# Eight-core attention and mixing kernel: chunk 0's turned queries in their own buffer, its stores split up among others, and one operand of the q sums in PSUM

### Which function is being tuned?

```python
def _L0_conv_ref(x, qkv_w, conv_w, conv_b, gamma, beta):
    qkv = jnp.einsum('oc,bchw->bohw', qkv_w, x).reshape(B, 3, HEADS, DIM_HEAD, N)
    q, k, v = (qkv[:, 0], qkv[:, 1], qkv[:, 2])
    q = jax.nn.softmax(q, axis=-2) * scale
    k = jax.nn.softmax(k, axis=-1)
    v = v / N
    context = jnp.einsum('bhdn,bhen->bhde', k, v)
    out = jnp.einsum('bhde,bhen->bhdn', context, q)
    out = out.reshape(B, HEADS * DIM_HEAD, H, W)
    y = jnp.einsum('oc,bchw->bohw', conv_w, out) + conv_b[None, :, None, None]
    mean = jnp.mean(y, axis=(2, 3), keepdims=True)
    var = jnp.var(y, axis=(2, 3), keepdims=True)
    y = (y - mean) * jax.lax.rsqrt(var + EPS)
    return y * gamma[None, :, None, None] + beta[None, :, None, None]
...
# layer 0, on x of shape (8, 256, 128, 128); _gn is a group norm with 32 groups
x = x + _L0_conv_ref(_gn(x), L0_conv_qkv_w, L0_conv_conv_w, L0_conv_conv_b, L0_conv_gamma, L0_conv_beta)
# layer 1: a 1x1 convolution with weights adapted to the image by its pooled channels
x = x + _L1_conv_ref(_gn(x), L1_conv_w_conv, L1_conv_w_se1, L1_conv_w_se_out)
```

### What does the change do?

The turned queries of chunk 0 go to `q_kept[:, 0, :]`, which nothing else uses until `copy_qT(NCH - 2)` at the end of the attention stage, in place of the first half of `qT`. Chunk 2's turn then waits for no store. The 16 transfers of chunk 0 are the same ones, counted on a semaphore of their own; four are issued in each of the loop's turns g = 1 to 4, behind the token load of that turn and, from g = 2, behind the four stores of chunk g - 1. The waits for chunk 0's stores move to the start of the query loads and to `copy_qT(NCH - 2)`. Apart from this `qs_most`, one column of an SBUF tile, becomes `ps_qs_most`, one column of PSUM; it is written by one VectorE instruction and read by the instruction that makes `mu`.

```diff
--- before.py
+++ after.py
@@ -98,7 +98,6 @@
         q_sb = work[:, 2 * T:4 * T].rearrange("p (u a d) -> p u a d", u=2, d=DH)
         q_tok = work[:, 2 * T:4 * T].rearrange("p (u t c) -> p u t c", u=2, t=NT)
         qT = work[:, 4 * T:6 * T].rearrange("p (u n) -> p u n", u=2)
-        qT_by_tile = [qT[:, u, :].rearrange("p (j t b) -> p t j b", t=NT, b=SQ) for u in range(2)]
         ws = sb("ws", [P, 2, NH, C], F32R)
         WS = ws[:, :, :, :]
         MThl = ws[:, :, :, :].rearrange("p s h c -> p (s h c)")[:, 0:2 * C].rearrange("p (s c) -> p s c", s=2)
@@ -106,6 +105,7 @@
         xhl = sb("xhl", [P, 2, 2, NH, T], F32R)
         qhl = sb("qhl", [P, 2, 2 * T], F32R)
         q_kept = sb("q_kept", [P, 2, T])
+        q_turned = [q_kept[:, 0, :] if g < PLAIN else qT[:, g % 2, :] for g in range(NCH - 2)]
         qhl_tok = qhl[:, :, :].rearrange("p u (t s c) -> p u t s c", t=NT, s=2)
         xt = sb("xt", [P, 2 * NT * S1C])
         xt_v = xt[:, :].rearrange("p (u t c) -> p u t c", u=2, t=NT)
@@ -145,7 +145,7 @@
         spread = pz[:, :].rearrange("p (h c) -> p h c", h=NH)
         z_diag = gram[:, HID:2 * HID]
         bn_rest = bn[:, :, :, :].rearrange("p h c s -> p (h c s)")[:, C:]
-        qs_last, qs_rows, qs_most = (bn_rest[:, n:n + 1] for n in range(3))
+        qs_last, qs_rows = (bn_rest[:, n:n + 1] for n in range(2))
         qinv = bn_rest[:, NCH:NCH + 2 * NT * HEADS].rearrange("p (u a) -> p u a", u=2)
         NADSQ, ADSQ, DEVSQ, MEANX = SVAR, D2, DEV, VAR1
@@ -189,9 +189,9 @@
         ps_S = [PS[:, 4 + (NCH - 1 - g) % 2, 0:S1C] for g in range(NCH - 1)] + [PS[:, 0, 0:S1C]]
         ps_gram, ps_qs = PS[:, 6, 0:2 * HID], PS[:, 1, 0:1]
-        def spilt(u, count):
-            return 16 * (P // SQ) * (count + (NT - 1 if u < PLAIN else 0))
+        def spilt(g):
+            return 16 * (P // SQ) * (g // 2 + 1 - (g % 2 < PLAIN))
         def by_tile(g, n):
@@ -200,6 +200,7 @@
         def tiles(g, n):
             return n if g < PLAIN else n.rearrange("p (t i b) -> p t i b", t=NT, b=SQ)
+        ps_qs_most = PS[:, 1, 8:9]
         ring = [PS[:, n, :] for n in (4, 5, 6, 7)]
         ps_sT, ps_ctx = [PS[:, 3, 0:P], PS[:, 2, 0:P]], PS[:, 7, 0:P]
         ps_mt, ps_gm = PS[:, 5, 0:C], PS[:, 3, 0:C]
@@ -240,7 +241,7 @@
         S_ps, acc_done, q_shift = (sem(n) for n in ("S_ps", "acc_done", "q_shift"))
         q_exp, q_inv, qn_ready, qh_ready, ql_ready = (sem(n) for n in ("q_exp", "q_inv", "qn_ready", "qh_ready", "ql_ready"))
         qT_ps, qT_sb, gram_ps = sem("qT_ps"), sem("qT_sb"), sem("gram_ps")
-        q_st = [sem(f"q_st{u}") for u in range(2)]
+        q_st, q_st_plain = [sem(f"q_st{u}") for u in range(2)], sem("q_st_plain")
         sT_ps, sT_act, sT_dve, ctx_ps, ctxm_ready, mt_ps = (
             sem(n) for n in ("sT_ps", "sT_act", "sT_dve", "ctx_ps", "ctxm_ready", "mt_ps"))
@@ -314,14 +315,18 @@
             def spill(g):
                 sp.wait_ge(qT_back, g + 1)
+                rows = q_dram[g].rearrange("(j a) (i n) -> i a j n", a=DH, n=P)
                 for i in range(P // SQ):
-                    src = qT[SQ * i:SQ * (i + 1), g % 2, :].rearrange("a (j n) -> a j n", n=P)
-                    if g < PLAIN:
-                        for t in range(NT):
-                            sp.dma_start(q_dram[g].rearrange("(j a) (t i b) -> i t a j b", a=DH, t=NT, b=SQ)[i, t],
-                                         src[:, :, SQ * t:SQ * (t + 1)]).then_inc(q_st[g % 2], 16)
-                    else:
-                        sp.dma_start(q_dram[g].rearrange("(j a) (i n) -> i a j n", a=DH, n=P)[i], src).then_inc(q_st[g % 2], 16)
+                    sp.dma_start(rows[i], q_turned[g][SQ * i:SQ * (i + 1), :].rearrange("a (j n) -> a j n", n=P))\
+                      .then_inc(q_st[g % 2], 16)
+            def spill_plain(i):
+                if i == 0:
+                    sp.wait_ge(qT_back, 1)
+                rows = q_dram[0].rearrange("(j a) (t i b) -> i t a j b", a=DH, t=NT, b=SQ)
+                src = q_turned[0][SQ * i:SQ * (i + 1), :].rearrange("a (j t b) -> a j t b", t=NT, b=SQ)
+                for t in range(NT):
+                    sp.dma_start(rows[i, t], src[:, :, t, :]).then_inc(q_st_plain, 16)
             def load_queries(n):
                 if n >= 6:
@@ -347,12 +352,15 @@
             sp.dma_start(se_dram, se_w[1][:, 0:J // 2, :]).then_inc(se_bounced, 16)
             for g in range(NCH - 2):
                 load_tokens(g + 2)
-                if g >= 1:
+                if g > PLAIN:
                     spill(g - 1)
+                if PLAIN <= g < PLAIN + P // SQ:
+                    spill_plain(g - PLAIN)
+            sp.wait_ge(q_st_plain, 16 * NT * (P // SQ))
             for u in range(2):
-                sp.wait_ge(q_st[u], spilt(u, NCH // 2 - 2))
+                sp.wait_ge(q_st[u], spilt(NCH - 6 + u))
             sp.wait_ge(qk_ps, NCH - 1)
             load_queries(0)
             sp.wait_ge(xl_ready, 2 * NCH - 5)
@@ -367,7 +375,7 @@
             sp.wait_ge(qT_ps, 2)
             load_queries(5)
             for u in range(2):
-                sp.wait_ge(q_st[u], spilt(u, NCH // 2 - 1))
+                sp.wait_ge(q_st[u], spilt(NCH - 4 + u))
             sp.wait_ge(se_bounced, 16)
             for n in range(6, PAIRS - 1):
                 load_queries(n)
@@ -587,6 +595,8 @@
             def copy_qT(g):
                 act.wait_ge(qT_ps, g - (NCH - 2) + 1)
+                if g == NCH - 2:
+                    act.wait_ge(q_st_plain, 16 * NT * (P // SQ))
                 if g == NCH - 1:
                     ins = sc.activation(q_kept[:, 1, :], ps_qT, ACT.Copy, accum_out=qs_last)
                 else:
@@ -1098,9 +1108,9 @@
             def transpose_q(g):
                 dve.wait_ge(qn_ready, g + 1)
-                if g >= 2:
-                    dve.wait_ge(q_st[g % 2], spilt(g % 2, g // 2))
-                v_.transpose(qT_by_tile[g % 2], q_tok[:, g % 2, :, :].rearrange("p t (j a) -> p t j a", a=DH)).then_inc(qT_back, 1)
+                if g >= PLAIN + 2:
+                    dve.wait_ge(q_st[g % 2], spilt(g - 2))
+                v_.transpose(q_turned[g].rearrange("p (j t b) -> p t j b", t=NT, b=SQ), q_tok[:, g % 2, :, :].rearrange("p t (j a) -> p t j a", a=DH)).then_inc(qT_back, 1)
             def sums_q(g):
                 u = g % 2
@@ -1163,10 +1173,10 @@
             dve.drain()
             dve.wait_ge(ctx_ps, 1)
             v_.scalar_tensor_tensor(ctxm[:, :], ps_ctx, sinv[:, 0:1], headmask[:, :], ALU.mult, ALU.mult).then_inc(ctxm_ready, 1)
-            v_.scalar_tensor_tensor(qs_most, ps_qs, 0.5, qs_rows, ALU.mult, ALU.add)
+            v_.scalar_tensor_tensor(ps_qs_most, ps_qs, 0.5, qs_rows, ALU.mult, ALU.add)
             dve.drain()
             dve.wait_ge(qT_sb, 2)
-            v_.scalar_tensor_tensor(mu[:, 0:1], qs_most, 1.0 / HEADS, qs_last, ALU.mult, ALU.add).then_inc(mu_ready, 1)
+            v_.scalar_tensor_tensor(mu[:, 0:1], ps_qs_most, 1.0 / HEADS, qs_last, ALU.mult, ALU.add).then_inc(mu_ready, 1)
             dve.drain()
             v_.tensor_scalar(mu[:, 1:2], mu[:, 0:1], -1.0 / N, None, ALU.mult)
             dve.drain()
```

### Where does the old version spend its time?

How to read it: one execution, slowest core, us unless ns; L and a number is a source line. 1 busy time by engine, 2 the same in 40 slices (tenths; PEclk the granted TensorE clock), 3 DMA queues, 4 the chain that set the end, 5 groups by cost and what they waited for, 6 DMA issues and landing times.

```text
span 396.1 us, 5932 instructions; the slowest of 8 cores (391.2 to 396.1 us)
## 1 busy us (share of the span) xinstructions
PE 332.8 (84%) x1999; PEld 291.8 (74%) x1999; DVE 309.4 (78%) x561; ACT 243.7 (62%) x433; POOL 244.0 (62%) x215
## 2 busy tenths in 40 slices
PE   0000069995999999999999998999999999999997
PEld 0000059884999999999999997788887888888885
DVE  3677776956799988988998887778893677777775
ACT  1000425883888889888888864789994344444441
POOL 3000012675899999999999975899993345445451
PEclk9999997996999999999999999999999999999999
DMA  7999969134455545455555449776570345445445
GB/s 201 323 340 346 333 199 242 60 77 127 118 161 159 157 139 135 140 151 161 160 160 142 133 140 263 242 266 227 159 160 2 146 172 213 192 180 213 182 191 212
DMA packets 51630, 72.50 MB, mean 183 GB/s; under 512 B 6288, under 2 KB 37904, under 8 KB 51344
## 3 DMA queue, kind: packets, MB, share of 16 engines
q1 hardware_dynamic: 51600, 72.12, 57.8%
HBM read 47.47 MB, written 25.69 MB: 185 GB/s over the span
## 4 chain that ended last, share of the span: by engine, by line
PE 76%; SPq 12%; DMA 5%; DVE 4%; POOL 1%; issue 1%; ACT 1%; DVEq 1%
PE PS L979 22%; PE PS L763 19%; PE PS L794 13%; PE PS L882 11%; SPq L302 8%; DMA x_sb<-x 4%; PE PS L802 3%; SPq L321 2%; PE PS L717 2%; SPq L306 1%; PE PS L771 1%; PE PS L746 1%; PE PS L956 1%; PE PS L775 1%; DVE bn L1039 1%
## 5 line engine op out<-in xcount | busy, mean ns | idle before, releaser
L763 PE MATMUL PS<-wqk,xhl 128*128 128x256 f32 x744 | 98.8, 288 | 0.0
L763 PEld LDWEIGHTS PS<-wqk,xhl 128*128 128x128 f32 x744 | 92.7, 191 | 0.2 <-issue 0.2
L979 PE MATMUL PS<-xhl,ws 128*128 128x512 f32 (+1 forms) x378 | 84.7, 386 | 0.0
L449 POOL TENSOR_TENSOR xhl<-work,xhl 128x512 fp32r<-128x512 f32 x59 | 76.3, 1293 | 7.3 <-ACT xhl L546 4.9
L979 PEld LDWEIGHTS PS<-xhl,ws 128*128 128x128 f32 x378 | 70.2, 188 | 14.3
L514 POOL TENSOR_TENSOR xhl<-x_sb,xhl 128x512 fp32r<-128x512 f32 x32 | 41.9, 1309 | 49.8 <-ACT xhl L695 45.4
L695 ACT ACTIVATE xhl<-x_sb 128x512 fp32r<-128x512 f32 x62 | 39.0, 632 | 45.1 <-PE PS L979 45.1
L794 PE MATMUL PS<-xt,work 128*128 128x258 f32 x256 | 65.7, 385 | 0.3 <-ACT work L569 0.3
L1239 DVE SCALAR_TENSOR_TENSOR x_sb<-PS,sm,x_sb 128x512 f32<-128x512 f32 (+1 forms) x65 | 46.0, 742 | 20.7 <-PE PS L979 20.6
L546 ACT ACTIVATE xhl<-x_sb,sm 128x512 fp32r<-128x512 f32 x63 | 44.8, 714 | 21.2 <-PE PS L763 11.9
L794 PEld LDWEIGHTS PS<-xt,work 128*128 128x128 f32 x256 | 44.7, 194 | 6.5 <-ACT work L569 0.5
(11 more groups left out here) (223 smaller groups left out, 582.1 us busy)
## 6 DMA issues: line engine op xcount, KB each, us to landing
xt<-x_tok SPq DMA_DIRECT2D x32, 512.0 KB, 4.2
x<-x_sb SPq DMA_DIRECT2D x31, 512.0 KB, 2.6
x_sb<-x SPq DMA_DIRECT2D x12, 1024.0 KB, 21.4
q_dram<-work SPq DMA_DIRECT2D x116, 64.0 KB, 3.0
work<-q_dram SPq DMA_DIRECT2D x8, 512.0 KB, 5.6
xt<-q_dram SPq DMA_DIRECT2D x6, 512.0 KB, 5.8
x_sb<-x SPq DMA_DIRECT2D x5, 512.0 KB, 19.4
work<-se_w SPq DMA_DIRECT2D x4, 512.0 KB, 7.4
```

The source lines that it names most:

```text
L449: gp.tensor_tensor(xhl[:, g % 2, 1, h, :], x_mid[:, h, :], xhl[:, g % 2, 0, h, :].bitcast(F32), ALU.subtract).then_inc(xl_ready, 1)
L763: last = mm(ps_qk[g % 2][:, t, :], xhl[:, g % 2, b, h, t * P:(t + 1) * P], wqk[:, a, h, :], start=(n == 0), stop=(n == len(PARTS) * NH - 1))
L979: last = mm(final(n, o, cols), WS[:, a, h, o * P:(o + 1) * P], parts[:, b, h, cols], start=(h == halves[0] and m == 0), stop=(h == halves[ ...
```

### What were the times without the change?

| what | measured |
|---|---|
| time, median of 3 runs | 397.5 us (396.97 to 397.75) |
| the profiled execution: own time / span of its slowest core | 397.85 us / 396.1 us |
| spans of the eight cores | 391.2 to 396.1 us |
| PE busy | 332.8 us, 84% of the span |
| DVE busy / ACT busy / POOL busy | 309.4 / 243.7 / 244.0 us |
| chain that ended last, share of the queue's lines 302, 321, 306 | 8%, 2%, 1% |
| granted clock in 85 to 90, 90 to 95, 95 to 100 and 100 to 105 us | 1.00, 0.70, 0.62, 1.00 |
| longest of the 16 store issues of line 321 in the chain | 2.89 us; the others mostly 0.43 us |
| the next chunk's four store issues (line 324) together / one issue of line 313 | 2.11 us / 0.55 us |
| the wait of line 1103 on core 1, the core with the shortest span | 3.7 us |

### What happened to the run time?

Change in run time: -1.7%.

The changed kernel takes 390.69 us, median of 4 runs, against 397.54 us before; the ratio is 0.983, with a 95% interval of 0.981 to 0.985. Three of the four runs took 390.64 to 390.75 us. One took 408.93 us, with two cores at a mean granted clock of about 0.92; such runs occur with every version of the kernel, and the ratios here leave them out, the medians do not. The profiled execution took 390.64 us; the span of its slowest core, now core 6, is 388.9 us, and the other cores lie between 386.4 and 388.6 us.

What follows compares the result with a forecast made beforehand. The prediction took TensorE to set the pace in the attention stage, with projections 5.3 us apart except around chunk 0's store. It summed 397.5 - 7.6 - 0.6 = 389.3 us, range 387.6 to 391.6.

Steps and rivals of the forecast that it cites:

- the store wait of chunk 0 with the slow clock behind it: Attention stage: VectorE's 5.60 us idle at chunk 2's turn and the lowered clock stretch two TensorE periods; removal gains 7.6 us.
- with a buffer of its own chunk 0 holds nobody up: Attention stage: reason given for the 7.6 us gain, that the wait and the slow clock behind it both go.
- The step on the operand: Where mixing weights are made: the one-column mu instruction falls from 1.31 to about 0.2 us, TensorE gains 0.6 us.
- The rival, a queue that falls behind in every turn: Store queue: turns of 7.4 us, three or four losing 2.1 us each, clock falls, near 399 us; slower given 0.04.

### Why was the prediction right, and what it missed?

- **The direction and most of the size were right: the measured gain is 6.85 us (397.54 to 390.69 us), 8.2 us were forecast.** The forecast took 7.6 us for the store wait of chunk 0 with the slow clock behind it, and 0.6 us for the instruction that makes mu. The main cause is that sixteen stores in one go no longer hold SyncE's queue for 10.3 us. In the kernel before, VectorE's turn of chunk 2 idled 5.60 us for the last of them, TensorE ran dry behind it, and the granted clock, which had been 1.00 (2.4 GHz), was 0.70 and 0.62 in the stretches from 90 to 95 and from 95 to 100 us; two periods of 5.32 us became 11.54 and 6.67 us, 7.6 us lost. With the change both periods are 5.32 us on all eight cores and the clock stays at 1.00 there. The sixteen stores also began late: chunk 0's queries were turned by 76.3 us, but a token load stood ahead of the stores in the queue and was issued only at 79.0 us. What another order of the queue would have brought was not tried.

- **The reason that the prediction gave for this was only half right.** It said that with a buffer of its own chunk 0 holds nobody up. With the own buffer and the sixteen stores still in one go the kernel was only 0.4% faster than before (ratio 0.996, 0.992 to 0.9997), about 396.0 us. Of this 1.6 us, 0.6 us belong to the operand in PSUM, by its own measurement below. The token load and chunk 1's stores stood in the queue behind the sixteen, and chunk 3's turn waited 5.55 us on the slowest core instead of chunk 2's. In the kernel before with only the sixteen transfers replaced by four larger ones (chunk 0's pixels then lie unsorted in memory), the shared half stayed, chunk 2's turn waited on no core, and both periods were 5.32 us on all eight. So the queue's hold is the cause and the shared buffer its first place to show. What the own buffer is for is to let the stores be spread: chunk 2's turn comes before the later groups of four are issued. That is argued from the order, as no run spread the stores of the shared half. Spreading them is worth the 5.3 us from 396.0 to 390.7 us; with the interval of the ratio it is 3.7 to 6.7 us.

- **The step on the operand was right.** About 0.2 us were forecast for the instruction that makes mu, and 0.6 us for TensorE. The instruction took 0.16 us where it had taken 1.31 us, and with the operand alone put back into SBUF it took 1.32 us again, ending with GpSimd's subtraction, TensorE idled 0.70 us, and the kernel took 391.36 us, against 390.69 us. From the sums to the end of the span that is 0.56 us more. The Trainium skill, page "SBUF — State Buffer", section "Who interferes with whom", says that a VectorE instruction with two SBUF inputs contends with a GpSimd instruction that reads SBUF, while one with at most one SBUF input, outside the modes that use two ports, does not. The traces agree: 1.31 us with both in SBUF, 0.16 us with one in PSUM, during the same kind of subtraction.

- **The rival, a queue that falls behind in every turn and brings 399 us, was priced by one long issue, and did not come true.** Its turn of 7.4 us put the long issue of 2.89 us on top of a group that already had its usual 0.43 us; the same terms give 7.0 us. A long hold did occur once on every core, in the store group of chunk 1 (2.5 to 3.3 us in place of 2.1 us), and a turn of the queue then took 5.97 us on the slowest core. But the transfers ahead had time to drain between the groups and the next turns took 4.7 and 5.3 us; chunk 3's turn started at 90.80 us without waiting, and on the one core where it waited, for 0.29 us, TensorE lost nothing. That the transfers drained is argued; the turns of the queue are shown.

- **The missing part is two terms that the sum did not have.** On the slowest cores, before and after, the stretch from the projection at about 84.2 us to the sums shrank by 6.70 us (160.93 to 154.23 us), not by 7.6 us. First, VectorE halts for 0.42 us in chunk 24 and one period of TensorE grows by 0.32 us, on every core. The change removed one wait from VectorE's stream, which moved every later instruction up by one place; with one wait that has long been met put in there the halt was gone from all eight cores, and the 27 periods behind the wait took 143.64 us instead of 143.96 us. That it hangs on the place in the stream is shown; that it is the fetch of instructions is a guess. The Trainium skill, page "Runtime: NRT & Kernel Launch", section "Instruction fetch mechanics", describes a fetch by blocks of 16 KiB, and says that the cost of crossing a boundary is mostly hidden; no run here tells whether this halt is such a crossing. Second, chunk 29's turn waited 0.61 us for chunk 27's stores, and the last period was 0.56 us longer than before (5.49 against 4.93 us). 7.57 - 0.32 - 0.56 = 6.69 us, within 0.01 us of the measured number. Why these stores landed late was not tried. On the four odd-numbered cores of the changed kernel the last period was 4.91 or 4.92 us, as on most cores before; on the even-numbered ones, the slowest among them, it was 5.10 to 5.49 us. In the kernel before with four larger stores for chunk 0 it was the odd-numbered cores that waited there, for 0.52 to 0.95 us. So late stores of this kind come without the change too, and which cores they hit differed between the kernels; that the slowest core was among them may be chance.

- **The rest is not told apart from the difference between executions.** The slowest cores' spans differ by 7.2 us (6.70 and 0.59 us, less 0.09 us of a later start), and the medians of the times by 6.85 us. The 0.59 us are the stretch behind the sums and agree with the 0.56 us of the operand.

### What carries over to other kernels?

A wait for "the buffer is still being stored" is also a statement about the queue that stores it: look how long the issues ahead took before giving the data a buffer of its own, because with that buffer alone the wait can move to the next user of the queue, as it did here for 5.55 us. Many small transfers that must be made did no harm here in groups that fit into the slack of each period, behind the transfers that somebody waits for. And a gap of some us on TensorE can cost more than itself: here it idled 5.0 us and the two periods lost 7.6 us, because the granted clock fell to 0.70 and 0.62 behind it and the next projection took 4.47 us in place of 3.12 us. Not every gap did this: on one core of the kernel with its own buffer and sixteen stores in one go, TensorE idled 2.8 us in one piece, the clock stayed at 1.00, and the two periods lost 3.4 us.

### What did the runs show of the hardware that was not expected?

- One taken-away wait on VectorE brought a halt of 0.42 us about 105 us later, on all eight cores, in the changed kernel and in both variants of it that kept the stream as long (the sixteen stores in one go, and the operand in SBUF), and one added wait removed it.
- A one-column instruction took 1.31 us beside a GpSimd subtraction and 0.16 us once one of its operands lay in PSUM instead of SBUF.
- The sixteen stores of 16 KB held the queue for 8.6 to 10.3 us on the seven cores of the kernel before where all of them stand in one group; the same stores in groups of four held it for 1.9 to 2.2 us each, about 8.0 us in all.
